# Layer norm split otherwise between VectorE and GpSimd, leaky relu in one ScalarE pass, and a new order of steps in a four-layer graph network

### What is the reference?

```python
def _layernorm(x, axis=-1, eps=1e-05):
    m = jnp.mean(x, axis=axis, keepdims=True)
    v = jnp.var(x, axis=axis, keepdims=True)
    return (x - m) / jnp.sqrt(v + eps)
...
# L0: three GCN layers, relu after the first two
out = einsum('bnm,bmh->bnh', adj, einsum('bnf,fh->bnh', x, W)) + b
# L1: graph attention
Wh = einsum('bsi,io->bso', x, W)
e = leaky_relu(Wh @ a[:256] + swapaxes(Wh @ a[256:], 1, 2), negative_slope=0.2)
attention = softmax(where(adj > 0.5, e, -9e15), axis=1)
out = elu(einsum('bst,bto->bso', attention, Wh))
# L2: GraphSAGE
agg = einsum('bij,bjf->bif', adj, x) / maximum(sum(adj, -1), 1e-6)
out = relu(einsum('bnf,of->bno', concatenate([x, agg], 2), W))
# L3: eight heads of 32 features
Xp = einsum('bnd,hdk->bhnk', X, Wp) + bp
Xc = einsum('bhnk,hjk->bhnj', Xp, C)
attn = tanh(A[:, None] * einsum('bhnj,bhmj->bhnm', Xc, Xp))
out = relu(einsum('bhnm,bhmk->bhnk', attn, Xp))
...
x = _layernorm(x + layer(x, adj))     # for L0, L1, L2, L3 in turn
```

### What was edited?

Four things are changed. In the layer norm VectorE makes only the moments; GpSimd adds epsilon in an operation of its own, and normalises by subtracting the mean where it added the negated one. Leaky relu is one ScalarE activation (`Prelu`) of the broadcast row part with the column part as its bias; the copy `wb` and GpSimd's four additions `z` are gone, the mask alone is added by VectorE as before, and the weight row is no longer scaled by 0.8. In the last layer's projection the rounded copy `Xh` and the low part `Xl` both read the product in PSUM and add the bias themselves, where they read the finished copy `Xp` before, so the bank is free when `Xl` is done. All engines get a new order of steps, and the banks are assigned anew.

```diff
@@ ORDER @@
     "sync": """
-        0.out 4.LA 4.LX
+        3.LA 3.LX 0.out
     "gpsimd": """
-        1.n2.1 2.n1.0 2.n1.1 2.mask3 1.af2 1.af3 0.n4.0 3.xs0 3.xs1 2.z0 0.n4.1 2.z1 2.z2 2.z3 1.n3.0 1.n3.1
-        2.pL1 3.xb 2.pL3 3.whole0 3.mask0 3.whole1 3.mask1 3.whole2 3.whole3 3.mask2 2.af0 2.af1 2.n2.0
+        1.n2.1 1.af2 2.n1.0 1.af3 2.n1.1 2.mask3 0.n4.0 0.n4.1 3.xs0 3.xs1 1.n3.0 1.n3.1 2.pL1 2.pL3 3.whole0
+        3.whole1 3.whole2 3.mask0 3.mask1 3.whole3 3.mask2 2.af0 3.xb 2.n2.0 2.af1
...
     "tensor": """
-        4.aT2 4.aT3 2.A1 4.a0.0 4.a0.1 2.vT0 2.vT1 4.w0.0 4.w0.1 2.Xp0 2.Xp1 3.at0 2.Xc0 2.Xn0 4.s1.0 2.Xn1
-        4.s1.1 2.S0 3.at1 2.S1 4.a1.0 2.Xc1 2.PV0 2.S2 4.a1.1 3.hp0 2.PV1 2.S3 4.s2.0 4.s2.1 2.PV2 2.S4 3.hp1
-        2.PV3 2.S5 4.a2.0 2.PV4 2.S6 4.a2.1 2.PV5 2.S7 3.zT0 2.PV6 5.aT0 3.zT1 2.T0 2.PV7 3.G0 2.T1 3.G1 3.A0
-        3.ag0 4.bc 3.ag1 5.aT1
+        1.S2 3.a1.1 1.PV1 1.S3 2.hp1 1.PV2 1.S4 3.s2.0 1.PV3 1.S5 3.s2.1 1.PV4 1.S6 3.a2.0 1.PV5 1.S7 3.a2.1
+        1.T0 2.zT0 2.zT1 1.PV6 1.PV7 2.G0 4.aT0 2.G1 1.T1 2.A0 3.bc 2.ag0 2.ag1 4.aT1 4.aT2 4.aT3 2.A1 4.a0.0
+        4.a0.1 2.vT0 2.vT1 4.w0.0 4.w0.1 2.Xp0 2.Xp1 3.at0 2.Xc0 3.at1 4.s1.0 4.s1.1 2.Xn0 2.Xn1 2.Xc1 2.S0
...
@@ BANK @@
...
-    "Xp0": (1, (("dve_g0", 1, -2), ("act_A", 1, 0),)),
-    "Xn0": (1, (("act_Xp", 0, 0),)),
-    "S0": (3, (("dve_Xc", 0, 0),), (("act_r0", 0, -2), ("act_z", 3, -1), ("dve_S", 15, 1),), (("dve_s1", 0, -2), ("dve_a2", 1, -1), ("dve_er", 1, 0),), (("act_Xp", 1, 0),)),
...
+    "Xp0": (6, (("dve_vT", 1, 0),)),
+    "Xp1": (0, (("act_A", 1, 0),)),
+    "S0": (0, (("dve_Xl", 1, 0),), (("dve_y", 1, -1), ("act_A", 0, 0),), (("dve_vT", 0, 0),), (("dve_s1", 1, -2), ("dve_Xc", 0, 0),)),
...
@@ -339,13 +336,15 @@
             def norm(i, q, src, dst, b):
                 half = slice(2 * q, 2 * q + 2)
-                pool.wait_ge(dve_ve[i].sem, dve_ve[i].at(b, q))
+                pool.wait_ge(dve_mv[i].sem, dve_mv[i].at(b, q))
+                pool.tensor_scalar(veps[i][:, half], mv[i][:, half, 1], LN_EPS, None, ALU.add).then_inc(pool_veps[i].sem, 1)
+                pool.wait_ge(pool_veps[i].sem, pool_veps[i].at(b, q))
                 pool.tensor_tensor(rstd[i][:, half], veps[i][:, half], mhalf[:, half], ALU.pow)\
                     .then_inc(pool_rstd[i].sem, 1)
                 pool.wait_ge(pool_rstd[i].sem, pool_rstd[i].at(b, q))
                 for t in (2 * q, 2 * q + 1):
-                    last = pool.tensor_scalar(dst[:, t, :], src[:, t, :], nmean[i][:, t:t + 1], rstd[i][:, t:t + 1],
-                                              ALU.add, ALU.mult)
+                    last = pool.tensor_scalar(dst[:, t, :], src[:, t, :], mv[i][:, t, 0:1], rstd[i][:, t:t + 1],
+                                              ALU.subtract, ALU.mult)
                 last.then_inc(pool_ln[i].sem, 1)
             def step(name, b):
@@ -373,11 +372,6 @@
                     pool.wait_ge(pool_whole.sem, pool_whole.at(b, m))
                     pool.tensor_scalar(mask[:, m, :], mask[:, m, :], 0.5, NEG_INF, ALU.is_le, ALU.mult)\
                         .then_inc(pool_mask.sem, 1)
-                elif name[0] == "z":
-                    t = int(name[1])
-                    pool.wait_ge(act_wb.sem, act_wb.at(b, 0))
-                    pool.wait_ge(pool_mask.sem, pool_mask.at(b, t))
-                    pool.tensor_tensor(mask[:, t, :], mask[:, t, :], wh1[:], ALU.add).then_inc(pool_z.sem, 1)
                 elif name[:2] == "pL":
                     t = int(name[2])
                     pool.wait_ge(act_p.sem, act_p.at(b, t))
@@ -462,9 +456,6 @@
                     if b >= 1:
                         act.wait_ge(pe_hp.sem, pe_hp.at(b - 1, 1))
                     act.activation(yH[:, h, :], bank(f"at{h}"), ACT.Copy).then_inc(act_y.sem, 1)
-                elif name == "wb":
-                    act.wait_ge(pe_bc.sem, pe_bc.at(b, 0))
-                    act.activation(wh1[:], bank("bc"), ACT.Copy, scale=ALPHA).then_inc(act_wb.sem, 1)
                 elif name[:2] == "zT":
                     k = int(name[2])
                     act.wait_ge(pe_zT.sem, pe_zT.at(b, k))
@@ -479,7 +470,7 @@
                     t = int(name[1])
                     act.wait_ge(pe_bc.sem, pe_bc.at(b, 0))
                     act.wait_ge(dve_d.sem, dve_d.at(b, 1))
-                    act.activation(E[:, t, :], bank("bc"), ACT.Relu, scale=1.0 - ALPHA, bias=w2col[:, t:t + 1])\
+                    act.activation(E[:, t, :], bank("bc"), ACT.Prelu, bias=w2col[:, t:t + 1], alpha=ALPHA)\
                         .then_inc(act_z.sem, 1)
                 elif name[:2] == "ex":
                     q = int(name[2])
@@ -526,10 +517,10 @@
                     act.activation(XpF[:, g, :], bank(name), ACT.Identity, bias=biasp[:, g:g + 1]).then_inc(act_Xp.sem, 1)
                 elif name[:2] == "Xh":
                     g = int(name[2])
-                    act.wait_ge(act_Xp.sem, act_Xp.at(b, g))
+                    act.wait_ge(pe_Xp.sem, pe_Xp.at(b, g))
                     if b >= 1:
                         act.wait_ge(pe_S.sem, pe_S.at(b - 1, 7))
-                    act.activation(XpH[:, g, :], XpF[:, g, :], ACT.Copy).then_inc(act_Xh.sem, 1)
+                    act.activation(XpH[:, g, :], bank(f"Xp{g}"), ACT.Identity, bias=biasp[:, g:g + 1]).then_inc(act_Xh.sem, 1)
                 elif name[:2] == "Xc":
                     g = int(name[2])
                     act.wait_ge(pe_Xc.sem, pe_Xc.at(b, g))
@@ -537,7 +528,6 @@
                 elif name[:2] == "Xn":
                     q = int(name[2])
                     act.wait_ge(pe_Xn.sem, pe_Xn.at(b, 1))
-                    act.wait_ge(dve_Xl.sem, dve_Xl.at(b, 1))
                     act.activation(XpN[:, 2 * q:2 * q + 2, :], flat(bank(name)), ACT.Copy).then_inc(act_Xn.sem, 1)
                 elif name[0] == "S":
                     i, j = int(name[1]), int(name[3])
@@ -583,7 +573,7 @@
                     split(wH[:, 2], wL[:, 2], rawW[:, 2])
                     dve.wait_ge(w_moved, 2)
                     dve.tensor_copy(wrow[:, 0, :], spare[:, 0:F]).then_inc(w_split, 1)
-                    dve.tensor_scalar(wrow[:, 1, :], spare[:, F:2 * F], 1.0 - ALPHA, None, ALU.mult).then_inc(w_split, 1)
+                    dve.tensor_copy(wrow[:, 1, :], spare[:, F:2 * F]).then_inc(w_split, 1)
                     done[0] += 2
                 elif step == "n1.1":
                     dve.wait_ge(rawW_loaded[3], 16)
@@ -606,7 +596,6 @@
                 dve.tensor_tensor(dst, source, f32(hi), ALU.subtract).then_inc(signal_.sem, 1)
             def moments(i, q, rows, b):
-                half = slice(2 * q, 2 * q + 2)
                 for t in (2 * q, 2 * q + 1):
                     last = dve.bn_stats(stats[i][:, t, :], rows[:, t, :])
                 last.then_inc(dve_bn[i].sem, 1)
@@ -614,9 +603,6 @@
                 for t in (2 * q, 2 * q + 1):
                     last = dve.bn_aggr(mv[i][:, t, :], stats[i][:, t, :])
                 last.then_inc(dve_mv[i].sem, 1)
-                dve.wait_ge(dve_mv[i].sem, dve_mv[i].at(b, q))
-                dve.tensor_scalar(veps[i][:, half], mv[i][:, half, 1], LN_EPS, None, ALU.add)
-                dve.tensor_scalar(nmean[i][:, half], mv[i][:, half, 0], -1.0, None, ALU.mult).then_inc(dve_ve[i].sem, 1)
             def step(name, b):
                 p = b % 2
@@ -670,7 +656,7 @@
                     t = int(name[1])
                     e = E[:, t, :]
                     dve.wait_ge(act_z.sem, act_z.at(b, t))
-                    dve.wait_ge(pool_z.sem, pool_z.at(b, t))
+                    dve.wait_ge(pool_mask.sem, pool_mask.at(b, t))
                     dve.tensor_tensor_reduce(out=e, in0=e, in1=mask[:, t, :], scale=-1.0, scalar=3.0e38, op0=ALU.add,
                                              op1=ALU.min, accum_out=nmax[:, t:t + 1]).then_inc(dve_m.sem, 1)
                 elif name[:2] == "pL":
@@ -739,7 +725,9 @@
                     moments("3", q, x2, b)
                 elif name[:2] == "Xl":
                     g = int(name[2])
-                    low(XpL[:, g, :], XpF[:, g, :], XpH[:, g, :], act_Xh, dve_Xl, b, g)
+                    dve.wait_ge(act_Xh.sem, act_Xh.at(b, g))
+                    dve.scalar_tensor_tensor(out=XpL[:, g, :], in0=bank(f"Xp{g}"), scalar=biasp[:, g:g + 1],
+                                             in1=f32(XpH[:, g, :]), op0=ALU.add, op1=ALU.subtract).then_inc(dve_Xl.sem, 1)
                 elif name[:2] == "Xc":
                     g = int(name[2])
                     low(XcL[:, g, :], bank(name), XcH[:, g, :], act_Xc, dve_Xc, b, g)
```

More of the change, by code:

```diff
@@ L26 @@
     """,
     "scalar": """
[L28 to L32, removed]
+        1.Xn1 3.deg 1.S0.0 3.r1.0 1.S0.1 3.h1.0 1.Xc1 2.er0 2.ex0 1.S1.0 1.S1.1 3.r1.1 3.h1.1 1.S2.0 1.S2.1
@@ L33 @@
+        1.S3.0 2.er1 1.S3.1 2.ex1 1.S4.0 3.s2.0 1.S4.1 1.PV0 3.s2.1 1.S5.0 1.S5.1 1.S6.0 1.S6.1 1.S7.0 1.S7.1
```

(75 more changed lines are left out.)

### Where does the old version spend its time?

How to read it: one execution, slowest core, us unless ns; L and a number is a source line. 1 busy time by engine, 2 the same in 40 slices (tenths; PEclk the granted TensorE clock), 3 DMA queues, 4 the chain that set the end, 5 groups by cost and what they waited for, 6 DMA issues and landing times.

```text
span 1375.2 us, 23302 instructions
## 1 busy us (share of the span) xinstructions
PE 1213.4 (88%) x8470; PEld 921.8 (67%) x8470; DVE 1081.7 (79%) x2228; ACT 849.9 (62%) x1425; POOL 788.5 (57%) x729
## 2 busy tenths in 40 slices
PE   5678998989999998999999899999989899996864
PEld 4567667667776767777676777777677677765451
DVE  3458797897969789796978979697887969786755
ACT  2353766767566676756567675757667575764624
POOL 5238456593755658385555838565584846556221
PEclk8989999999999999999999999999999999998988
DMA  3100000100100010100001000100010010000000
GB/s 104 46 31 17 29 19 16 32 32 32 32 32 16 16 32 31 31 32 32 16 16 32 31 32 32 32 17 16 32 31 31 32 32 17 16 1 16 1 16 16
DMA packets 30769, 37.05 MB, mean 27 GB/s; under 512 B 4672, under 2 KB 22208, under 8 KB 30656
## 3 DMA queue, kind: packets, MB, share of 16 engines
q1 hardware_dynamic: 30656, 35.56, 8.1%
HBM read 27.17 MB, written 8.39 MB: 26 GB/s over the span
## 4 chain that ended last, share of the span: by engine, by line
PE 43%; DVE 26%; POOL 19%; issue 9%; ACT 1%; DMA 1%; POOLq 0%; DVEq 0%; SPq 0%
PE PS L813 31%; DVE attn L757 7%; POOL mask L380 6%; POOL x L347 6%; PE PS L955 6%; DVE stats L611 4%; POOL rstd L343 4%; PE PS L968 3%; POOL sL L357 2%; DVE el L662 2%; DVE zL L606 2%; PE PS L830 2%; DVE mv L615 1%; DVE x L763 1%; DVE x L640 1%
## 5 line engine op out<-in xcount | busy, mean ns | idle before, releaser
L757 DVE TENSOR_TENSOR attn<-PS,adjF 128x1024 f32<-128x1024 f32 x256 | 301.0, 1217 | 55.1 <-PE PS L955 55.0
L546 ACT ACTIVATE attn<-attn 128x1024 f32<-128x1024 f32 x256 | 267.0, 1054 | 94.4 <-DVE attn L757 88.5
L369 POOL TENSOR_TENSOR mask<-adjH,adjL 128x512 f32<-128x512 f32 x64 | 84.9, 1336 | 204.5 <-PE PS L813 201.9
L391 POOL TENSOR_TENSOR adjF<-adjH,adjL 128x512 f32<-128x512 f32 x64 | 86.7, 1364 | 193.4 <-DVE attn L757 192.1
L347 POOL TENSOR_SCALAR x<-x,nmean,rstd 128x256 f32<-128x256 f32 x256 | 180.8, 716 | 13.4
L343 POOL TENSOR_TENSOR rstd<-veps,mhalf 128x2 f32<-128x2 f32 x128 | 97.5, 762 | 126.2 <-DVE nmean L619 123.1
L968 PE MATMUL PS<-attn,A 128*32 128x512 f32 x1024 | 137.4, 609 | 4.2 <-ACT pvR L552 2.1
L374 POOL TENSOR_SCALAR mask<-mask 128x512 f32<-128x512 f32 x64 | 125.2, 1957 | 5.7
L813 PE MATMUL PS<-adjH,sH 128*128 128x512 f32 x256 | 106.1, 415 | 15.9 <-DVE adjL L606 14.4
L813 PE MATMUL PS<-adjL,sH 128*128 128x512 f32 x256 | 101.6, 397 | 0.0
L813 PE MATMUL PS<-adjH,sL 128*128 128x512 f32 x256 | 101.3, 396 | 0.0
(11 more groups left out here) (153 smaller groups left out, 3868.2 us busy)
## 6 DMA issues: line engine op xcount, KB each, us to landing
adjN<-in_adj SPq DMA_DIRECT2D x16, 1024.0 KB, 5.5
x<-in_x SPq DMA_DIRECT2D x16, 512.0 KB, 3.9
out<-x SPq DMA_DIRECT2D x16, 512.0 KB, 2.9
raw<-in_L_gnn_W SPq DMA_DIRECT2D x4, 256.0 KB, 7.0
raw<-in_L_gnn_W SPq DMA_DIRECT2D x1, 512.0 KB, 4.8
raw<-in_L_gnn_Wp SPq DMA_DIRECT2D x2, 128.0 KB, 5.2
bias<-in_L_gnn_b SPq DMA_DIRECT2D x1, 128.0 KB, 4.5
raw<-in_L_gnn_C SPq DMA_DIRECT2D x8, 4.0 KB, 1.7
```

The source lines that it names most:

```text
L391: pool.tensor_tensor(adjF[:, m, :], f32(adjH[p][:, m, :]), f32(adjL[p][:, m, :]), ALU.add)\
L546: act.activation(a[:], a[:], ACT.Tanh).then_inc(act_S.sem, 1)
L757: dve.tensor_tensor(attn[(2 * i + j) % 4][:], PS[:, first:first + 2, :], adjF[:, m:m + 1, :].broadcast_to([P, 2, N]), ALU.mult).then_inc(d ...
```

### How fast was the old version?

| what | value |
|---|---|
| time, median of 3 runs | 1377.04 us (1375.72 to 1379.56) |
| the profiled execution | 1376.97 us, span 1375.2 us |
| TensorE (PE) busy | 1213.4 us, 88% of the span |
| TensorE weight loads (PEld) busy | 921.8 us, 67% |
| VectorE (DVE) busy | 1081.7 us, 79% |
| ScalarE (ACT) busy | 849.9 us, 62% |
| GpSimd (POOL) busy | 788.5 us, 57% |
| mean granted TensorE clock | 0.967 of full speed |
| chain that ended last, by engine | PE 43%, DVE 26%, POOL 19%, issue 9% |

### Did it help?

Run time went up by 5.2%.

The changed kernel takes 1447.58 us (1445.79 to 1449.32, 4 runs) against 1376.61 us of before on the same chip: a ratio of 1.0515, 95% interval 1.0494 to 1.0535. It is some 71 us slower; 1325 us was forecast.

The account below looks back on a forecast made before the run. TensorE was taken to bound the kernel, with some 5.2 us of waiting per graph; 5 to 6 us off the chain against 2 to 3 added should return 3 to 3.5: 76.5 us a graph, 1325 us in all, range 1295 to 1362.

Parts of the forecast that it names:

- mask additions and small VectorE operations leave the chain of waits: GpSimd's mask additions and VectorE's two small operations of each half norm: about 5 to 6 us leave the chain per graph.
- one small GpSimd operation per half norm enters it: Epsilon addition ahead of each power in the layer norm: 2 to 3 us per graph added to the chain.
- the new order uses the slack: New order of steps can use the slack freed; with the removed work, 3 to 3.5 us back per graph.
- TensorE was the bound: TensorE bounds the steady state: busy for 74.62 of the 79.80 us of one graph.
- ceiling of 5.2 us per graph: TensorE's waiting per graph; no order of the same matmuls saves more than about 16 x 5.2 = 83 us.
- with ramp and drain unchanged: Time at the start and end of the kernel, around the 16 graphs, was taken to stay the same.
- a bound of 5.4 from the power's duration: Eight added epsilon operations of a graph, at the power's 0.68 us, cost GpSimd at most 5.4 us.
- the 2 to 3 us that the sum put on the path for it: About half of the added epsilon operations' cost of at most 5.4 us per graph, counted on the chain.
- the removed work as the source: Operations struck out lie partly on the path behind TensorE's waits; about 5 to 6 us per graph leave the chain.
- The rival it named: Strongest way to slower, norms lined up and table loads: 1 us more per graph gives about 1393 us; slower 0.10.
- the new order lines the norms up behind the added operations: First half of the way to slower: layer norms wait behind the added GpSimd operations; slower had 0.10.
- a table of its own for leaky relu: Second half of the way to slower: two ScalarE table loads of 1.3 us a graph; slower had 0.10.

### Why was the prediction wrong?

The forecast was 1325 us, by three terms: mask additions and small VectorE operations leave the chain of waits, one small GpSimd operation per half norm enters it, and the new order uses the slack.

**The step that failed** is the term that was not in the sum. The prediction priced what the diff adds as instructions and what it strikes out, and took the normalisation, which stays, at its old duration. In the diff that instruction changes from add, multiply with the negated mean to subtract, multiply with the mean: the same numbers come out, in the same shape, on the same engine. On GpSimd it went from a median of 560 to 1232 ns, and from a mean of 716 to 1290, which is 147 us over 256 of them.

**Main cause of the measured outcome:** the subtraction in GpSimd's operation with two scalars. With that one token put back to add and nothing else moved, the changed kernel took 1305.71 us instead of 1447.58; with that one token put into the kernel before, it went from 1376.55 to 1494.0. Both of these normalise x plus the mean, which is not the layer norm, so they serve for the times alone: on the same numbers the instruction is fast with add and slow with subtract. The other thing new in the instruction, a scalar read out of the moments tile, is cleared: with that alone the kernel before took 1374.56 us and the instruction 714 ns. With multiply, add it took 556 ns (median), and with a subtraction first or second 1224 to 1231.

**Why so much of it reached the end.** GpSimd was busy for 57% of the span before, and the idle rest did not absorb the loss, because the normalisation stands between the moments and the transposes that TensorE waits for, and because other work of GpSimd that TensorE waits for stands behind it in GpSimd's order. Such is the low part of an operand that GpSimd makes (L356): before the first matmuls of the product that needs it (L801), TensorE sat idle until it was done for 37.9 us in the changed kernel, and for 5.0 us with add in place of subtract. The changed kernel's line, then the one with add:

```profile
L801 PE MATMUL PS<-adjH,sH 128*128 128x512 f32 x256 | 118.2, 462 | 45.3 <-POOL sL L356 37.9
```

```profile
L801 PE MATMUL PS<-adjH,sH 128*128 128x512 f32 x256 | 106.9, 417 | 12.8 <-POOL sL L356 5.0
```

In the chain that ended last, normalisations went from 6% to 17%, GpSimd from 19% to 33%. Against the same kernel with add, GpSimd does 163.6 us more in normalisations (328.2 and 164.6), and the time differs by 142 us. TensorE shows both halves of it: its busy time for the same 8470 matmuls is 1234.5 us against 1199.5, at a mean granted clock of 0.942 against 0.971 of full speed, and its idle time is 209.5 us against 104.0. One such wait shows how the two hang together. TensorE stood idle for 3.43 us until GpSimd, behind two pairs of normalisations of 3.50 and 2.44 us, had made a low part; then its matmuls ran for 2.73 us at a granted clock of 0.50 (1.2 GHz), where the clock was 1.00 (2.4 GHz) ahead of the wait and again later. Columns are start and end, length, busy us (instructions) of PE, PEld, DVE, ACT, POOL, then granted clock, DMA share and GB/s:

```profile
628.00:638.28 10.28, 9.86 (x74) 8.96 (x74) 9.40 (x27) 7.09 (x14) 7.42 (x8) 1.00 0.07 24
638.28:641.71 3.43, 0.00 (x0) 0.00 (x0) 3.40 (x7) 3.16 (x9) 3.40 (x4) 0.94 0.45 153
641.71:644.44 2.73, 2.73 (x7) 2.15 (x8) 1.56 (x6) 0.20 (x1) 2.54 (x4) 0.50 0.01 3
644.81:652.56 7.75, 7.37 (x36) 5.77 (x35) 4.29 (x9) 4.87 (x10) 6.69 (x7) 1.00 0.00 0
```

**What the prediction had right.** TensorE was the bound: with add in place of subtract it is busy for 72.97 of the 74.00 us of a graph, so some 4 of the 5 us of waiting per graph came back. The prediction's ceiling of 5.2 us per graph was still too low, since it held the busy time of 74.62 us as fixed: with the waits gone the same matmuls took 72.97, at a granted clock of 1.00 where it had been 0.98.

The layer norm of the reference, with the mean negated by one more small GpSimd operation so that add, multiply can stay, gave 1325.78 us, where 1325 had been forecast for a normalisation at its old price. That closeness is luck: two terms of the sum were off and cancel. The forecast was 16 graphs of 76.5 us and, "with ramp and drain unchanged", about 101 us around them. An addition that GpSimd makes once a graph (L363 before, L362 or L364 later) shows by its starts how often a graph comes, here as the mean of 12 graphs (79.5 us before, where the forecast went by one graph's 79.80), and the rest of the measured time lies around the 16 graphs:

| kernel | us per graph | around 16 graphs, us |
|---|---|---|
| before | 79.5 | 105 |
| changed | 83.1 | 119 |
| changed, with add in place of subtract | 74.0 | 122 |
| changed operations in the old order, with add | 77.3 | 105 |
| changed, with the negated mean and add | 75.2 | 122 |

So a graph took 1.3 us less than forecast, 21 us over 16, although the kernel of the last row pays for eight operations of 0.286 us per graph that the sum did not have; and the time around the graphs came out 21 us above the forecast's 101. It grew with the new order, by 14 to 18 us, and not with the changed operations in the old one. The added epsilon operation takes 0.286 us, 2.3 us per graph, against a bound of 5.4 from the power's duration; the 2 to 3 us that the sum put on the path for it were about all of it.

**What it had only half right.** It spoke of the removed work as the source and of the order as what follows. With all changed operations but the old order, and add, the kernel took 1340.79 us, 34 us less than before. The new order brings about as much again: 3.3 us per graph, some 52 us, less the 17 us at the start and the end.

**The rival it named** had two halves. One was that the new order lines the norms up behind the added operations; with add in place of subtract the same order with the same operations took 1305.71 us, so that is not what cost. The other was a table of its own for leaky relu, two loads a graph. The trace after holds one load of 1283 ns in the whole execution, with leaky relu, exponential and tanh in turn on the same engine. The Trainium skill (ScalarE activation tables: per-element evaluation and per-set limits, section What a function is on this engine) says that two functions of one set need no switch and that different sets are one load of 1283 ns apart; the trace agrees, with its one load of 1283 ns and none between these functions. The forecast had given slower 0.10, on the wrong mechanism.

### What carries over to other kernels?

An instruction that stays in a diff with another operation is a new instruction: give it a price of its own, or keep the old form until a row shows the new one. On GpSimd here, an operation with two scalars is cheap as add, multiply or multiply, add, and costs 2.2 times as much with a subtraction in it; a mean negated in a 286 ns operation pays for two tiles that are each 0.67 us faster. And when an engine at 57% of the span makes the step that others wait for, what counts is its share of the chain, not its idle time.

### What did the runs show of the hardware that was not expected?

For 128 x 256 numbers, GpSimd's operation with two scalars took 560 ns (median) as add, multiply, 556 as multiply, add, and 1224 to 1232 with a subtraction first or second. The subtraction of two tensors shows no such price: in the changed kernel with add in place of subtract, the subtraction that makes a low part and the addition that makes the dense adjacency, both of 128 x 512, have medians of 1282 and 1296 ns:

```profile
L378 POOL TENSOR_TENSOR pL<-E,pH x32: 1266/1282/1352, 75.2 to 1181.2; 128x512 fp32r<-128x512 f32 x32
```

```profile
L385 POOL TENSOR_TENSOR adjF<-adjH,adjL x64: 1264/1296/1695, 103.4 to 1226.5; 128x512 f32<-128x512 f32 x64
```

So a subtraction with two scalars took about as long for 256 columns as one of two tensors for 512. The Trainium skill (GPSIMD Engine Reference, section 4.1, Engine selection) tells GpSimd's elementwise operations apart by their tensor inputs, with those of one input at roughly line rate. The trace does not agree for the pairs with a subtraction: both forms have one tensor input, and one takes 2.2 times as long as the other, so here the measurement decides. Why the subtraction is slow inside GpSimd, no trace of this case shows; comparisons in first place were in all kernels (the mask, 1957 ns for 512 columns), but were not varied.
